# Four graph layers on one core: picked layers ended in node chunks, a reordered step in the last layer, and a fourth mask slot in two layers

**Profile.** One profiled execution on the slowest core, in us unless ns is written; L12 is line 12 of the kernel. 1 busy time (PEld: TensorE's weight loads), 2 busy tenths in 40 slices (PEclk: granted clock), 3 DMA queues, 4 the chain that ended last, 5 costly groups with the idle time before them and its releaser, 6 DMA issues.

```text
span 10410.6 us, 130490 instructions
## 1 busy us (share of the span) xinstructions
PE 7884.5 (76%) x35883; PEld 4277.5 (41%) x35883; DVE 7462.5 (72%) x13916; ACT 2854.7 (27%) x12162; POOL 7962.2 (76%) x5210
## 2 busy tenths in 40 slices
PE   0999994999946767767666676645999992888884
PEld 0565552555522323323222232223655662544552
DVE  2566551444428999999898998987888882677774
ACT  0111110000006666666666666642000000000000
POOL 4788885777758888888888888856888884677766
PEclk6999996999967777777777777767999995999997
DMA  1333331222215666666665665656222221333332
GB/s 36 102 105 99 98 87 34 65 69 67 64 25 163 188 182 187 194 182 193 177 177 173 182 190 170 177 176 183 78 77 77 77 69 42 86 87 92 92 92 47
DMA packets 490986, 1213.44 MB, mean 117 GB/s; under 512 B 236992, under 2 KB 273195, under 8 KB 470102
## 3 DMA queue, kind: packets, MB, share of 16 engines
q1 hardware_dynamic: 241732, 994.11, 29.5%
q0 software_dynamic: 213680, 110.92, 9.2%
q10 hardware_dynamic: 35440, 106.85, 3.3%
HBM read 417.99 MB, written 787.23 MB: 116 GB/s over the span
## 4 chain that ended last, share of the span: by engine, by line
POOL 48%; PE 19%; issue 15%; DVE 14%; DMA 2%; ACT 1%; SPq 1%; DVEq 0%; POOLq 0%; ACTq 0%
POOL arena L524 48%; PE PS L885 15%; DVE arena L1281 3%; PE PS L907 2%; DVE arena L1333 1%; DVE arena L1344 1%; PE PS L904 1%; DVE arena L1341 1%; DVE arena L1544 1%; DVE arena L1548 1%; DVE arena L1588 1%; DVE arena L1325 1%; DVE arena L1293 1%; DVE arena L1666 1%; DMA arena<-d_feat,srci 1%
## 5 line engine op out<-in xcount | busy, mean ns | idle before, releaser
L885 PE MATMUL PS<-arena,TB 125*128 125x500 bf16 (+1 forms) x18711 | 4081.4, 374 | 172.7 <-DVE arena L1281 139.3
L524 POOL DMA_INDIRECT arena<-d_feat,srci x1650 | 3245.4, 1967 | 539.0 <-issue 499.3
L885 PEld LDWEIGHTS PS<-arena,TB 125*128 125x128 bf16 x18711 | 1847.2, 100 | 2083.2 <-issue 261.4
L524 POOL DMA_INDIRECT arena<-d_h,srci x1518 | 1980.5, 1305 | 646.0 <-issue 452.3
L735 ACT ACTIVATE arena<-PS,arena 125x32 f32<-125x32 f32 x10560 | 1920.8, 488 | 255.4 <-DMA arena<-d_feat,srci 255.4
L1293 DVE SCALAR_TENSOR_TENSOR arena<-arena,lane,PS 128x500 f32<-128x500 f16 x891 | 631.4, 710 | 1320.9 <-PE PS L885 625.7
L1281 DVE TENSOR_SCALAR arena<-arena,lane 125x2000 bf16<-125x2000 f16 (+3 forms) x1848 | 1206.0, 711 | 331.1 <-PE PS L885 276.7
L524 POOL DMA_INDIRECT arena<-d_rel,irel x858 | 1200.0, 1399 | 306.4 <-issue 261.2
L524 POOL DMA_INDIRECT arena<-d_nn,srci x759 | 1025.9, 1352 | 526.1 <-issue 221.6
L1019 PE MATMUL PS<-arena,ident 125*125 125x512 f32 x1650 | 1091.5, 749 | 208.5 <-DVE arena L1548 207.8
L1588 DVE SCALAR_TENSOR_TENSOR arena<-arena 125x512 f32<-125x512 f32 x1485 | 1134.1, 764 | 0.3
(11 more groups left out here) (262 smaller groups left out, 5863.5 us busy)
## 6 DMA issues: line engine op xcount, KB each, us to landing
d_soft_den<-arena SPq DMA_DIRECT2D x330, 560.0 KB
d_soft_num<-arena SPq DMA_DIRECT2D x330, 560.0 KB
d_soft_max<-arena SPq DMA_DIRECT2D x165, 1120.0 KB
d_x<-arena ACTq DMA_DIRECT2D x165, 241.7 KB
arena<-d_x SPq DMA_DIRECT2D x165, 241.7 KB
d_rel<-arena SPq DMA_DIRECT2D x50, 669.4 KB
arena<-d_pick SPq DMA_DIRECT2D x33, 875.0 KB
arena<-d_lane SPq DMA_DIRECT2D x33, 875.0 KB
```

The costliest lines, as they stand in the source:

```text
L524: gp.indirect_dma_start(out=dst, out_offset=None, in_=table, in_offset=bass.IndirectOffsetOnAxis(ap=index, axis=0)).then_inc(S(sem), 16)
L885: ins = pe.matmul(PS[:, 2048 + (q % 3) * 512:2048 + (q % 3) * 512 + w], TB[:, part, g * LANES * F:(g + 1) * LANES * F], OH[L][i][:, g, at: ...
```

**Old kernel.**

| what | value |
| --- | --- |
| time, median of 3 runs | 10395.99 us (10373.93 to 10407.21) |
| profiled execution: its own time, its span | 10412.42 us, 10410.6 us |
| busy share of the span: PE, DVE, ACT, POOL | 76%, 72%, 27%, 76% |
| middle of conv2, 2500 to 2700 us: PE, DVE, POOL busy; granted PE clock | 199.76, 101.29, 150.55 us of 200; 1.00 |
| loop of nn, 8920 to 10247 us: PE, DVE, POOL busy; granted PE clock | 1157.34, 979.60, 936.66 us of 1327; 0.92 |
| chain that ended last, by engine | POOL 48%, PE 19%, issue 15%, DVE 14%, DMA 2% |

**Computes.**

```python
h = relu(layernorm(x)); x = x + gcn_conv(relu(gcn_conv(h, W1, b1)), W2, b2)   # conv1, conv2
h = relu(layernorm(x)); x = x + edge_softmax_layer(h, edge_attr_16, ...)      # soft
h = relu(layernorm(x)); x = x + relational_layer(h, edge_attr_16, edge_type)  # rel
h = relu(layernorm(x))                                                        # nn
weights = (edge_attr_8 @ edge_w + edge_b).reshape(-1, 16, 16)
msg = einsum('eoi,ei->eo', weights, h[src])
x = x + (h @ root_w + root_b).at[dst].add(msg)
```

**Change tried.** The nodes' 50 columns are cut into three chunks of 20, 20 and 10. Each chunk's end gathers have a semaphore of their own, and the work behind them (sum, layer norm, transposes, matmuls, table store) is done by chunk in all four picked layers. In the step of nn, DVE does the third and fourth products ahead of the work on the gathered rows, whose multiply and reduce are set apart around the fifth mask. The seventh set of conv2 and nn gets a fourth accumulator (column 1536 of PSUM) and a fourth mask slot, so the other six take the first three in turn. In nn, SP no longer waits for the stored table before it loads codes; DVE waits for it ahead of its loop. Some buffers move in the arena.

```diff
...
+TAIL = ((0, 20), (20, 40), (40, J))
+NT = len(TAIL)
...
+QUADS = tuple(tuple((a, min(a + Q4, hi)) for a in range(lo, hi, Q4)) for lo, hi in TAIL)
+TRIOS = tuple(tuple((a, min(a + 3, hi)) for a in range(lo, hi, 3)) for lo, hi in TAIL)
...
+FOURTH = ("conv2", "nn")
+
+
+def acc_slot(L, q):
+
+    return 3 if q == 6 and L in FOURTH else q % 3
+
+
+def acc_at(L, q):
+
+    return 1536 if acc_slot(L, q) == 3 else 2048 + acc_slot(L, q) * 512
+
+
+def last_use(L, q):
+
+    if acc_slot(L, q) == 3:
+        return q - NQ[L]
+    if q >= 3:
+        return q - 3
+    return q + 3 - NQ[L] if L in FOURTH else NQ[L] - 3 + (q - NQ[L]) % 3 - NQ[L]
...
-            sp.wait_ge(S("nn_rows"), 1)
-            sp.dma_start(d_nn.rearrange("(p j) c -> p j c", p=P), TP[:, :, 0:PW]).then_inc(S("tab_nn"), 16)
-            sp.wait_ge(S("tab_nn"), 16)
+            for c, (lo, hi) in enumerate(TAIL):
+                sp.wait_ge(S("nn_rows"), c + 1)
+                sp.dma_start(d_nn.rearrange("(p j) c -> p j c", p=P)[:, lo:hi, :], TP[:, lo:hi, 0:PW]).then_inc(S("tab_nn"), 16)
             narrow("nn")
-            sp.wait_ge(S("x_out"), 1)
-            sp.dma_start(nodes(out), flat(x)).then_inc(S("out"), 16)
-            sp.wait_ge(S("out"), 16)
+            for c, (lo, hi) in enumerate(TAIL):
+                sp.wait_ge(S("x_out"), c + 1)
+                sp.dma_start(nodes(out)[:, lo * F:hi * F], flat(x[:, lo:hi, :])).then_inc(S("out"), 16)
+            sp.wait_ge(S("out"), 16 * NT)
 
 
         @block.gpsimd
...
-                for j in range(J):
-                    gather(NS[:, j * w:(j + 1) * w], d_run[L], endpos[:, j:j + 1], "n_ns")
+                for c, (lo, hi) in enumerate(TAIL):
+                    for j in range(lo, hi):
+                        gather(NS[:, j * w:(j + 1) * w], d_run[L], endpos[:, j:j + 1], f"n_ns{c}")
...
+            for c, (lo, hi) in enumerate(TAIL):
+                root(f"ln4_{c}", lo, hi)
+                for n, (a, e) in enumerate(QUADS[c], NQUAD[c]):
+                    act.wait_ge(S("t3"), n + 1)
+                    act.activation(nodeT[:, a * P:e * P], PS[0:F, (n % 2) * 512:(n % 2) * 512 + (e - a) * P],
+                                   ACT.Copy).then_inc(S("t3_ev"), 1)
+                for n, (a, e) in enumerate(TRIOS[c], NTRIO[c]):
+                    act.wait_ge(S("nn_mm"), n + 1)
+                    at = 1024 + (n % 2) * 512
+                    act.activation(TP[:, a:e, :], PS[0:P, at:at + (e - a) * (PW + F)].rearrange("p (j c) -> p j c", j=e - a),
+                                   ACT.Copy).then_inc(S("nn_ev"), 1)
+                act.wait_ge(S("nn_ev"), NTRIO[c + 1])
+                act.activation(tmp2[:, lo:hi, :], TP[:, lo:hi, PW:PW + F], ACT.Copy).then_inc(S("nn_rows"), 1)
             picked("nn")
...
-                if q >= 3:
-                    pe.wait_ge(S("n_mk"), upto(L, "mk", nq * b + q - 2))
+                if last_use(L, q) >= 0:
+                    pe.wait_ge(S("n_mk"), upto(L, "mk", nq * b + last_use(L, q) + 1))
                 elif not start:
-                    pe.wait_ge(S("n_mk"), upto(L, "mk", nq * (b - 1) + nq - 2 + (q - nq) % 3))
+                    pe.wait_ge(S("n_mk"), upto(L, "mk", nq * (b - 1) + nq + last_use(L, q) + 1))
                 w = picked_cols(L, q)
                 for g in range(NG):
                     for part in range(PARTS):
-                        ins = pe.matmul(PS[:, 2048 + (q % 3) * 512:2048 + (q % 3) * 512 + w],
+                        ins = pe.matmul(PS[:, acc_at(L, q):acc_at(L, q) + w],
                                         TB[:, part, g * LANES * F:(g + 1) * LANES * F], OH[L][i][:, g, at:at + w],
                                         start=g == 0 and part == 0, stop=g == NG - 1 and part == PARTS - 1)
...
+            def hidden_out(c, a, e):
+                for j in range(a, e):
+                    at = 2048 + c * 512 + (j - TAIL[c][0]) * F
+                    ins = pe.matmul(PS[0:P, at:at + F], HT32[:, j * P:(j + 1) * P], w2[:, :], start=True, stop=True)
+                if e == TAIL[c][1]:
+                    ins.then_inc(S("conv2_in"), 1)
+
+            for c in range(NT):
+                pe.wait_ge(S("agg1"), c + 1)
+                for n, (a, e) in enumerate(QUADS[c], NQUAD[c]):
+                    node_transposes("t1", n, a, e)
+                    pe.wait_ge(S("t1_ev"), n + 1)
+                    if n >= 2:
+                        pe.wait_ge(S("hid_ev"), n - 1)
+                    pe.matmul(PS[0:2 * F, 1024 + (n % 2) * 512:1024 + (n % 2) * 512 + (e - a) * P], w1[:, :],
+                              nodeT[:, a * P:e * P], start=True, stop=True).then_inc(S("hid"), 1)
+                    if n > NQUAD[c]:
+                        pe.wait_ge(S("hid_ev"), n)
+                        hidden_out(c, a - Q4, a)
+                pe.wait_ge(S("hid_ev"), NQUAD[c + 1])
+                hidden_out(c, *QUADS[c][-1])
...
-                ns = NS[:, 0:J * w].rearrange("p (j c) -> p j c", j=J)
-                link(v.tensor_tensor(ns, ns, bc(has[:, :], w), ALU.mult))
+
+            def tail_rows(L, c):
+                w, (lo, hi) = WIDTH[L], TAIL[c]
+                dve.wait_ge(S(f"n_ns{c}"), upto(L, f"ns{c}", 16 * (hi - lo)))
+                ns = NS[:, lo * w:hi * w].rearrange("p (j c) -> p j c", j=hi - lo)
+                link(v.tensor_tensor(ns, ns, bc(has[:, lo:hi], w), ALU.mult))
                 return ns
...
-                def pooled_messages(b, s, k):
+                def weigh_rows(b, s, k):
 
                     n, own = NP[L], S("n_dve")
                     dve.wait_ge(S(f"n_g{s}"), upto(L, f"g{s}", 16 * n * (k + 1)))
                     rows = GN[:, s].rearrange("p t (o k) -> p t o k", k=K9)
                     v.tensor_tensor(rows, rows, E9[:, s, 0:n, :].unsqueeze(2).broadcast_to([P, n, F, K9]),
                                     ALU.mult).then_inc(own, 1)
+
+                def pooled_messages(b, s):
+
+                    n, own = NP[L], S("n_dve")
                     dve.wait_ge(own, 12 * NBL + 3 * b + 2)
+                    rows = GN[:, s].rearrange("p t (o k) -> p t o k", k=K9)
                     v.tensor_reduce(MN[:, 0:n, :], rows, X, ALU.add).then_inc(own, 1)
                     dve.wait_ge(own, 12 * NBL + 3 * b + 3)
...
-                    if L == "nn" and last:
-                        pooled_messages(*last[0:3])
-                    if L != "nn" and last:
+                    if L == "nn":
+                        product(b, s, 2)
+                        product(b, s, 3)
+                        if last:
+                            weigh_rows(*last[0:3])
+                        mask(b, s, 4, not last)
+                        if last:
+                            pooled_messages(*last[0:2])
+                        mask(b, s, 5, not last)
+                        product(b, s, 4)
+                        if last:
+                            scans(*last, 0, 8)
+                        mask(b, s, 6, not last)
+                        product(b, s, 5)
+                        if last:
+                            scans(*last, 8, F)
+                        return
+                    if last:
                         scans(*last, 0, 4)
                     for q in range(4, nq):
                         mask(b, s, q, not last)
-                        if L == "nn":
-                            for u in ((2, 3), (4,), (5,))[q - 4]:
-                                product(b, s, u)
-                            if last and q < 6:
-                                scans(*last, 8 * (q - 4), 8 * (q - 3))
-                        elif last and q == 4:
+                        if last and q == 4:
                             scans(*last, 4, F)
                     if L == "conv1":
                         split_edges(b, s, k, first)
...
+                if L == "nn":
+                    dve.wait_ge(S("tab_nn"), 16 * NT)
...
-            ns = picked("conv1")
-            link(v.tensor_tensor(h[:, :, :], ns, h[:, :, :], ALU.add))
-            v.tensor_tensor(h[:, :, :], h[:, :, :], bc(dinv[:, :], F), ALU.mult).then_inc(S("agg1"), 1)
-            dve.wait_ge(S("conv2_in"), 1)
-            for a, b in ((0, 32), (32, J)):
-                ins = v.tensor_tensor(h[:, a:b, :], PS[0:P, 2048 + a * F:2048 + b * F].rearrange("p (j f) -> p j f", f=F),
-                                      bc(dinv[:, a:b], F), ALU.mult)
-            ins.then_inc(S("h_conv2"), 1)
-            dve.wait_ge(S("h_conv2"), 1)
-            ns = picked("conv2")
-            link(v.tensor_tensor(h[:, :, :], ns, h[:, :, :], ALU.add))
-            link(v.tensor_tensor(h[:, :, :], h[:, :, :], bc(dinv[:, :], F), ALU.mult))
-            link(v.tensor_tensor(h[:, :, :], h[:, :, :], mid(bias[:, 0, :], J), ALU.add))
-            link(v.tensor_tensor(x[:, :, :], x[:, :, :], h[:, :, :], ALU.add))
-            norm("ln2", "h_soft")
+            picked("conv1")
+
+            def aggregate(c):
+
+                lo, hi = TAIL[c]
```

(166 more changed lines are left out.)

16 lines of the change are left out of this document (removed).

**Effect.** Faster: a run takes 2.4% less time than it did.

The changed kernel takes 10149.61 us (median of 10 runs, 10092.13 to 10198.09) against 10394.81 us before (10 runs): a ratio of 0.9756, 95% interval 0.9725 to 0.9787 (the two medians alone give 0.9764). The profiled execution has a span of 10174.1 us, 236.5 us less than before.

What follows compares the result with a forecast made beforehand. It took nn's loop, where PE waits about 6 us of each 44.4 us step for DVE, as the main source of gain: 225 us there plus 32, 57, 12 and 3 at layer ends, 329 us, giving 10070 us, within 10010 and 10150.

Steps and rivals of the forecast that it cites:

- the largest term: Loop of nn: 7 us saved in each step of 44.4 us, over 32 steps 225 us.
- The ends: 32 + 12 + 57 + 3 = 104 us: Ends of layers, first 40 columns' work sliding under POOL's gathers: conv1 32 us, conv2 12, rel 57, nn 3.
- The fourth slot brings nothing in conv2: Loop of conv2: no gain from the fourth slot, since PE is busy 199.76 of 200 us there.
- The changed order ends PE's wait for the product, and the slot ends a wait for DVE: Step of nn: early products target PE's wait of about 6 us; the seventh set no longer awaits DVE's late slot.
- Without waits a step of PE is 36.8 us: Step of nn: six sets at 5.42 us and a shorter seventh of about 4.3 us come to 36.8 us.
- The matmuls of the seventh set: Step of nn: the 4.84 us rows right behind PE's wait should shrink too; no size given.
- POOL's pace is 37.9 us, and two buffers let it lag for most of the loop: Loop of nn: POOL waits 6.4 us a step, so needs 37.9 us itself; two gather buffers allow lag most of the loop.
- The way to a slower time: Loop of nn: DVE limits, 32 steps grow 3 us each, ends give only 60 us: 10,430 us; slower by over 0.3%: chance 0.03.

**Why the prediction was right on the whole, and where it missed.**

The measured 10149.61 us lie 0.4 us inside the upper end of the stated range, 10010 to 10150 us, and the ten runs spread from 10092 to 10198 us: that the time fell inside is luck, as the largest term was missed by 86 of 225 us.

Two causes carry the measured gain of 245 us. The chunked ends give about 107 us, since work on the first 40 node columns runs under the gathers of the later ones: the kernel with the old step and three slots, ends chunked, runs at 0.9893 of the kernel before. The loop of nn gives 138.7 us (1467.6 to 1328.9), and this needs the new order of the products together with the fourth slot: the order alone gives nothing (1469.8 us), the slot alone 54.8 us (1412.8 us).

- *The ends: 32 + 12 + 57 + 3 = 104 us.* Right in the sum: 33.3, 10.9, 56.5 and 6.6 us in the two traces, the last twice its 3 us. In rel's end the parts came otherwise than forecast: the table store of 40.19 us left the path wholly and did not shrink to its last fifth, a wait for SP and the codes of 16.9 us stands there in place of 7.5, and of the matmuls' 25.53 us, which were to vanish mostly, 16.21 us stay.
- *The fourth slot brings nothing in conv2, as PE is busy 199.76 of 200 us.* Nearly right: its loop became 7.2 us shorter, 0.6%. That is the slot, as without it the loop took 1219.9 and 1220.1 us, with it 1212.5 us.
- *The changed order ends PE's wait for the product, and the slot ends a wait for DVE.* Right for the two together. The prediction did not split the gain; my later guess that the order has the main part was wrong: with the new order alone the loop took 1469.8 us, because PE then waited 4.86 us for the seventh mask at the head of the next step. With the slot alone it took 1412.8 us. A DVE block of 7.2 us (3.60 us each, multiply and reduce of the gathered rows) holds up two things that PE needs. Freeing one shows the other.
- *Without waits a step of PE is 36.8 us.* Right: the multiply of the gathered rows came every 36.5 us in the first steps after the change, and with three gathers left out PE was busy 700 of 700 us and the loop 238.9 us shorter than before the change. The matmuls of the seventh set, which stood behind PE's wait, shrank from 5.04 us (4.84 us of them in the chain) to 3.51 us, as forecast.
- *POOL's pace is 37.9 us, and two buffers let it lag for most of the loop, so 7 us a step and 225 us in all.* This is the step that failed, and it explains the 79.6 us between 10070 and 10149.61 us: the loop gave 86.3 us less than that, while the ends and conv2 gave some 10 us more. First, the pace: POOL's became about 40 us, because its gathers grew from 1352 to 1421 ns on average. The lead of the two buffers shrank by some 3.5 us a step instead of 1.1 (37.9 less 36.8), and was gone after some ten steps. From there DVE waited for gathered rows. With 20 gathers a block instead of 23 the loop fell from 1328.9 to 1228.7 us, so POOL did hold it. Second, the lag: buffers filled ahead put POOL's work off and do not lessen it. With DVE's scans and one-hots thinned out POOL's pace was 38.0 us, about what was forecast, and yet the loop took 1271.6 us and not the forecast 1242.6 us, since 33 blocks at 37.9 us are 1251 us by themselves. Reckoned from that run, some 57 of the missing 86 us come from the longer gathers and some 29 us from the lag.
- *Why the gathers grew.* POOL's pace was worked out from a step in which it stood still for 6.4 us beside DVE's last scans. Without that rest its gathers run beside these scans too, where one took 2.19 us instead of 1.21, and two beside one-hots took 2.06 and 2.32 us, where they had taken 1.44 and 1.46 us before. With scans and one-hots thinned out, gathers fell back to 1345 ns, the step to 38.0 us and the kernel to 0.970 of before; with the loads of the codes left out instead, gathers stayed at 1416 ns. Why the one-hots cost more than before, and the share of each, stay open.
- *The way to a slower time: the fifth mask waits for the multiply, and DVE becomes the limit.* The wait for the fifth mask came, up to 3.9 us for PE, but its cause is the gathers: DVE's multiply waits for their rows. With 20 gathers a block DVE kept up with PE at 36.5 us a step.

The unchanged middle of the kernel took 14.9 us more in this one profile. The six runs of the variants, on two other chips, differ among themselves by 11 us in the same stretch, so nothing is read into it.

**What to carry to other kernels.**

When one long block on an engine holds up another engine at several places, ending one of the waits alone may give nothing: look for the next thing that the same block delays, and change both. Work out the pace of the next engine in line from the state in which it no longer rests, since its rest may have been the time in which it would have been disturbed. Buffers filled ahead postpone the work of a slower engine: over a whole loop its blocks add up all the same (33 of about 40 us in the 1328.9 us here). At the end of a layer whose gathers set the pace, work in chunks behind them shortens the tail to the last chunk, as the 107 us of the ends show.

**What the runs showed of the hardware.**

A gather issued by POOL stretches beside some of DVE's work and not beside the rest. The same gather took 1.21 us while DVE stood idle; 3.52 us beside the 3.61 us multiply of two buffers, ending about 1.1 us after it; and 1.21 us beside the 3.59 us reduce of one buffer that follows it.

The Trainium skill, "SBUF — State Buffer", section "SBUF: two separate sides", says that DVE and GpSimd (POOL here) share a port pair under an exclusive lock: whichever starts first holds it for its whole instruction. Of DVE's operations this concerns those in a 2-port mode and, only against a GpSimd operation that reads SBUF, those with two SBUF inputs. The 3.52 us gather beside the two-input multiply agrees with that, as the gathers of this kernel read their indices from SBUF. The short scans, also of two inputs, stretched only some of the gathers beside them: 1.21 us beside the first eight, 2.19 us beside the second.

A wait of PE also cost time behind it. With the new order alone, PE stood still for 4.86 us, and the next 21 matmuls took 7.18 us instead of 4.59. Behind the wait the granted clock was 0.50 (1.2 GHz) from 9324.44 to 9329.50 us and 1.00 (2.4 GHz) again from 9330.50 us; over 8900 to 9900 us it was 0.92, against 1.00 with 20 gathers a block, where PE never waited from 8900 to 9600 us. So this wait cost about half as much again behind it, 2.59 us.
